# Last stage of a graph network kernel: each triangle of the adjacency stored whole, four wide blocks in place of seven

**Trace summary.** The page is one execution under the profiler, slowest core; times in us unless marked ns, Lnnn a source line. Parts: engine busy times, 40 slices in busy tenths (PEclk is TensorE's granted clock), DMA queues, the critical chain, the costliest instruction groups (busy, mean ns, idle before and its releaser), DMA issues.

```text
span 1449.5 us, 25740 instructions
## 1 busy us (share of the span) xinstructions
PE 1262.6 (87%) x8325; PEld 956.0 (66%) x8325; DVE 975.3 (67%) x2837; ACT 868.7 (60%) x1715; POOL 370.2 (26%) x547
## 2 busy tenths in 40 slices
PE   7985688999999999999998668989898979769997
PEld 3663566667666666676666426877677768439997
DVE  4553467776767767767676527888788979565554
ACT  1330477666776776676776327655765667656663
POOL 0000012221222222222221202221222155425553
PEclk9996799999999999999999889999999989889999
DMA  8001332122222211222220000000000000000111
GB/s 233 13 1 27 80 77 65 50 55 53 59 65 65 60 50 50 52 56 58 58 59 1 1 7 1 1 1 1 0 0 0 0 1 1 0 1 16 31 31 44
DMA packets 47689, 51.54 MB, mean 36 GB/s; under 512 B 9031, under 2 KB 27646, under 8 KB 47614
## 3 DMA queue, kind: packets, MB, share of 16 engines
q1 hardware_dynamic: 47614, 50.59, 13.3%
HBM read 12.81 MB, written 4.19 MB: 12 GB/s over the span
## 4 chain that ended last, share of the span: by engine, by line
PE 63%; DVE 14%; ACT 11%; issue 6%; SPq 3%; POOL 2%; DMA 1%; DVEq 0%; ACTq 0%; POOLq 0%
PE bank L439 9%; PE bank L659 8%; PE bank L481 5%; PE bank L567 4%; PE bank L528 3%; PE bank L781 3%; PE bank L547 3%; PE bank L682 3%; SPq L394 3%; PE bank L683 2%; PE bank L684 2%; PE bank L636 2%; PE bank L745 2%; PE bank L746 2%; ACT arena L898 2%
## 5 line engine op out<-in xcount | busy, mean ns | idle before, releaser
L439 PEld LDWEIGHTS bank<-ident,arena 128*128 128x128 f32 x1488 | 184.5, 146 | 133.9 <-issue 80.9
L439 PE MATMUL bank<-ident,arena 128*128 128x128 f32 x1488 | 230.7, 284 | 46.6 <-POOL arena L1484 9.0
L1165 DVE CUSTOM_DVE_ANT_0 arena<-bank,maskb 128x512 f32<-128x512 f32 x256 | 171.5, 685 | 102.5 <-PE bank L547 102.3
L846 ACT ACTIVATE arena<-arena,negmax 128x512 f32<-128x512 f32 x256 | 183.6, 717 | 62.5 <-DVE negmax L1165 61.6
L547 PE MATMUL bank<-Ks,Qs 128*128 128x512 f32 x256 | 141.4, 554 | 25.3 <-ACT arena L851 13.2
L898 ACT ACTIVATE arena<-bank,lbias 128x512 f32<-128x512 f32 (+1 forms) x252 | 148.0, 635 | 24.3 <-PE bank L693 15.3
L659 PE MATMUL bank<-adjT,arena 128*128 128x512 f32 x256 | 132.9, 620 | 14.5 <-DVE arena L1244 14.5
L1415 POOL TENSOR_SCALAR vpe<-mv 128x4 f32<-128x4 f32 x64 | 16.9, 264 | 456.1 <-DVE mv L1113 456.1
L682 PE MATMUL bank<-rounded,Qs 128*128 128x512 f32 (+1 forms) x252 | 99.3, 394 | 33.4 <-DVE ag L1251 33.2
L1459 POOL CAST rounded<-H 128x512 fp32r (+1 forms) x72 | 65.9, 923 | 237.2 <-DVE H L1276 128.7
L683 PE MATMUL bank<-ag,Qs 128*128 128x512 f32 (+1 forms) x252 | 95.3, 378 | 0.0
(11 more groups left out here) (285 smaller groups left out, 3079.9 us busy)
## 6 DMA issues: line engine op xcount, KB each, us to landing
Qs<-q_high SPq DMA_DIRECT2D x128, 64.0 KB, 2.0
Ks<-k_high SPq DMA_DIRECT2D x128, 64.0 KB, 2.0
Qs<-q_low SPq DMA_DIRECT2D x128, 64.0 KB, 2.0
Ks<-k_low SPq DMA_DIRECT2D x128, 64.0 KB, 2.0
arena<-in_x SPq DMA_DIRECT2D x16, 256.0 KB, 2.8
out<-arena SPq DMA_DIRECT2D x16, 256.0 KB, 2.3
arena<-in_adj SPq DMA_DIRECT2D x1, 1024.0 KB, 5.2
W<-in_L_gnn_W SPq DMA_DIRECT2D x2, 128.0 KB, 2.2
```

What stands on the lines that cost most here:

```text
L439: ins = tr(dst[:, t * P:(t + 1) * P], src(t), ident[:])
L846: go(prob[n % 4], prob[n % 4], ACT.Exp, bias=negmax[p][:, n:n + 1], scale=-1.0, accum_out=sums[p][:, n:n + 1]).then_inc(s["probs_ready"], 1)
L1165: v.tensor_tensor_reduce(out=prob[n % 4], in0=bank[n % 4][:, :], in1=maskb[:, tasks[n][0], :], scale=1.0, scalar=3.0e38, op0=ALU.add, op1= ...
```

**Old kernel.**

| | us |
|---|---|
| time, median of 3 runs (lowest, highest) | 1452.79 (1452.75, 1453.57) |
| the profiled execution's own time | 1451.23 |
| its span in the profile | 1449.5 |
| TensorE busy in the span | 1262.6 (87%) |
| VectorE busy | 975.3 (67%) |
| ScalarE busy | 868.7 (60%) |
| GpSimd busy | 370.2 (26%) |

**Task.**

```python
adj_0 = jnp.diag(jnp.diagonal(adj))
adj_1 = jnp.triu(adj, k=1)
adj_2 = jnp.tril(adj, k=-1)
h = jnp.einsum('bjf,kfo->kbjo', x, W)
out = jnp.einsum('ij,bjo->bio', adj_0, h[0]) + jnp.einsum('ij,bjo->bio', adj_1, h[1]) + jnp.einsum('ij,bjo->bio', adj_2, h[2])
return out + bias[None, None, :]
...
x = _layernorm(x + _L3_gnn_ref(x, L3_gnn_W, adj, L3_gnn_bias), axis=-1)
```

**Change tried.** Both triangles are stored whole, 0 outside them, each in a high and a low part: the upper one in `Qs`, the lower one in `Lh` (which lies where `maskb` was, no longer in use then) and `ag`. For each tile of 128 source nodes one block then runs from the edge of the matrix to the end of the diagonal block: 128, 256, 384 and 512 columns. GpSimd makes them from `adjT` by a select, a rounding copy and a subtraction for each of the eight blocks.

```diff
         adjT = sb("adjT", [P, NT, N])
+        with nc.sbuf_tensor("Lh", [P, NT, N], F32R) as Lh:
+            pass
         maskb = sb("maskb", [P, NT, N])
...
-        adj_high, adj_low = Qs
+        up_high, up_low = Qs
+        lo_high, lo_low = Lh, ag
         diag_tiles = tiles(19)
-        adj_blocks = ag[:, :, :].rearrange("p a (t d) -> p a t d", t=NT)
-        above, below = (slice(2 * n, 2 * n + 2) for n in range(2))
...
-        triangles = arena[:, 20, 0:2 * P].rearrange("p (a d) -> p a d", a=2)
+        triangle = [arena[:, 10 + p, :] for p in range(2)]
...
                     for t in reversed(range(NT)):
-                        if t > 0:
-                            three_passes(bank[2][:, 0:t * P], x % 2, t, adj_high[:, t, 0:t * P], adj_low[:, t, 0:t * P], t == NT - 1)
-                        ins = three_passes(bank[2][:, t * P:(t + 1) * P], x % 2, t, adj_blocks[:, 0, t, :], adj_blocks[:, 1, t, :], False)
+                        cut = slice(0, (t + 1) * P)
+                        ins = three_passes(bank[2][:, cut], x % 2, t, up_high[:, t, cut], up_low[:, t, cut], t == NT - 1)
                     ins.then_inc(s["e_up"], 1)
                     if x >= 1:
                         pe.wait_ge(s["e_loF"], x)
                     for t in range(NT):
-                        if t < NT - 1:
-                            three_passes(bank[3][:, (t + 1) * P:N], x % 2, t, adj_high[:, t, (t + 1) * P:N], adj_low[:, t, (t + 1) * P:N], t == 0)
-                        ins = three_passes(bank[3][:, t * P:(t + 1) * P], x % 2, t, adj_blocks[:, 2, t, :], adj_blocks[:, 3, t, :], False)
+                        cut = slice(t * P, N)
+                        ins = three_passes(bank[3][:, cut], x % 2, t, lo_high[:, t, cut], lo_low[:, t, cut], t == 0)
                     ins.then_inc(s["e_lo"], 1)
...
-                    for k, sign in enumerate((1, -1)):
-                        g.affine_select(out=triangles[:, k, :], in_=ones[:], compare_op=ALU.is_gt, fill=0.0, base=0,
-                                        pattern=[[-sign, P]], channel_multiplier=sign)
...
-                    for t in range(NT):
-                        made(g.tensor_copy(adj_high[:, t, :], adjT[:, t, :]))
-                    for t in range(NT):
-                        made(g.tensor_tensor(adj_low[:, t, :], adjT[:, t, :], adj_high[:, t, :].bitcast(F32), ALU.subtract))
-                    for k, place in enumerate((above, below)):
-                        for part, whole in enumerate((adj_high, adj_low)):
-                            for t in range(NT):
-                                ins = g.tensor_tensor(adj_blocks[:, place, t, :][:, part, :], whole[:, t, t * P:(t + 1) * P].bitcast(F32),
-                                                      triangles[:, k, :], ALU.mult)
+                    for t in range(NT):
+                        for k, (high, low, cut) in enumerate(((up_high, up_low, slice(0, (t + 1) * P)), (lo_high, lo_low, slice(t * P, N)))):
+                            w = cut.stop - cut.start
+                            made(g.affine_select(out=triangle[k][:, 0:w], in_=adjT[:, t, cut], compare_op=ALU.is_gt, fill=0.0,
+                                                 base=(0 if k else t * P), pattern=[[1 if k else -1, w]], channel_multiplier=-1 if k else 1))
+                            made(g.tensor_copy(high[:, t, cut], triangle[k][:, 0:w]))
+                            ins = g.tensor_tensor(low[:, t, cut], triangle[k][:, 0:w], high[:, t, cut].bitcast(F32), ALU.subtract)
                     ins.then_inc(s["split_ready"], 1)
```

**Forecast.** TensorE alone was taken to bound the last stage: 1.4 us less per batch, 22.5 us over 16 batches, less 1 us for seams, gave 1431.5 us, range 1428.5 to 1437.

**Outcome.** Run time went down by 1.5%.

| | before, us | after, us |
|---|---|---|
| time, median (lowest, highest; 4 runs each) | 1453.18 (1452.75, 1454.72) | 1431.84 (1427.34, 1436.65) |
| ratio to before, 95% interval | | 0.9852 (0.9818 to 0.9886) |
| span of the profiled execution | 1449.5 | 1434.9 |
| TensorE busy, matmuls | 1262.6 (8325) | 1246.5 (8037) |
| last stage, first activation of L955 (after: L954) to the end | 157.2 | 139.4 |

The kernel is faster by 1.5%. The last stage alone is 17.8 us shorter; the spans differ by only 14.6 us, because in this profiled run the last stage began 3.3 us later than in the one of before (1295.6 against 1292.3), a lag that comes from the stages ahead of it.

A forecast was written before the change was run, and what follows sets the result against it.

The forecast's parts named there:

- TensorE alone sets the pace: Last stage: TensorE, busy 17.00 of 17 us, was said to bound it; other engines need 5.5 us or less per batch.
- the new 7.3 us a batch: Last stage: predicted period after the change, still above ScalarE's 5.5 us, so nearly all the saving should be kept.
- 1 us off for seams: Last stage: 1 us taken off the 22.5 us saving for seams between groups.
- waits among the other engines may cost a little: Last stage: waits among ScalarE, VectorE and GpSimd might cost a little; no size given.
- The cost of 512 columns: Triangles' matmuls in the last stage: one of 512 columns was taken to cost 0.215 us, by subtracting record overlap.
- the saving per batch: Both triangles, last stage: 0.235 us less per pass and triangle, 1.4 us per batch, 22.5 us over 16 batches.
- Preparation off the path: GpSimd's preparation, before the last stage: somewhat more work on wide tiles, hidden by 18 us of slack.
- The fall that the prediction feared: Last stage: granted clock falls from 1.00 to 0.83, 16 periods take 140.7 us, not 138.7, time 1455; no separate chance given.

**Why the prediction was right, and which terms were off.**

**The main cause.** In the last stage of the kernel before, TensorE works without a gap and alone sets the pace, and a row of narrow matmuls, each with a load of 128 columns of weights, goes no faster than one in 0.11 us. Blocks of 128 columns pay that floor in full, and 256 columns cost no more than 0.12. Merging four 128-wide blocks into one of 512 exchanges 4 x 0.112 for 0.23 us, six times a batch (three passes in each of two triangles): the two triangles went from 5.07 to 3.78 us and the batch from 8.67 to 7.38. With the new storage kept and only the seven blocks put back, the triangles took 5.07 us again, the batch 8.67, and the kernel 0.9988 (0.9969 to 1.0008) of its time before. So storage and preparation have no part in the gain.

**It is the floor, not the number of instructions.** With the 512-wide block cut into two of 256 there are 6 more matmuls a batch, and a batch took only 0.05 us more. With the remaining 128-wide block cut into two of 64 there are 6 more as well, and a batch took 8.06 us in place of 7.38, 0.11 us for each (the 7.38 is that of the kernel with GpSimd's root moved ahead, to which this cut was added).

The records point to the load of the weights as the floor. In the run with 64-wide blocks a matmul could start 0.03 us after another, but the loads kept 0.11 us between their starts there too. By the Trainium skill, TensorE: Matmul & The Clock Gate, section on LDWEIGHTS, a load takes the columns of the weights over 1.2, 107 ns for 128; the 0.11 us between starts agrees. The load rows say how tight this was: they were busy 17.00 of 17 us before, and 7.12 of 7.38 after. By the Trainium skill, Perfetto Trace Analysis, section on identifying the most-contended engine, how close TensorE is to its peak is to be read from that share and from the share of peak arithmetic, and not from the matmuls' busy time; here the trace agrees as to the matmuls, whose share was full before and after, though a batch became 1.29 us shorter. No run here changed the width of the weights, so that the load is the floor is argued from these records and not shown by an experiment.

**TensorE alone sets the pace: right before the change, not quite after it.** The prediction compared the new 7.3 us a batch with ScalarE's 5.5 us of busy time and found the rest slack, with 1 us off for seams; that waits among the other engines may cost a little it said, but put no number on it. The weak step is that comparison: busy time bounds an engine, not a ring of waits. ScalarE and GpSimd, neither busy for more than 70% of the stretch, hand normalizations, copies and a root (the normalization's factor, made from the variance) round in 7.66 us, which lay hidden under 8.67 and came to stand above 7.38. TensorE ran at 7.38 for nine steps all the same, until the lead of the others was used up, and then waited 0.28 us in each of four. With the root put ahead of the biased copy in GpSimd's order every full step was 7.38 us and the stage took 136.5 us, in place of 139.4 and 138.9 in two profiles of the changed kernel. Of the 2.9 us to the first, 1.5 lie in the last steps and 0.9 in the filling of the pipeline, and 0.5 are the clock's, as said below: the ring and the order of GpSimd behind it cost 2.4 us. With one triangle alone made whole (8.01 us a batch) TensorE had even steps to the run-out, so there the ring cost nothing in them.

**The cost of 512 columns was taken too low.** The prediction got 0.215 us by subtracting an overlap from a group's mean of 378 ns; that group mixed in a narrower form. The pure form lasts 390 ns and its starts are 0.23 us apart. So the saving per batch was 1.29 us, not 1.4, and 20.6 us in 16 batches, not 22.5.

**Preparation off the path: right.** GpSimd's part took 16.4 us, where somewhat more than the 16.7 of before was expected, and ended 19 us ahead of the end of the stage that hides it.

**The clock.** The fall that the prediction feared did not come: the granted clock stayed at 1.00 (2.4 GHz) in the steady part with the wider blocks. The 0.83 that it took for a level is the mean of a stretch of 15 us (1240 to 1255 us of the kernel before), in which both levels, 1.00 and 0.50, occur. What did differ is the start of the stage: after an idle stretch of 4.43 us TensorE's first turns ran at 1.2 GHz in the first profile of the changed kernel (four in 1.10 us) and at 2.4 GHz in the second and in the kernel before (four in 0.63 us), and the filling was 21.1 and 20.7 us long. That is 0.5 us, and belongs to the profile and not to the change, since the same kernel shows both.

**The sum.** 20.6 us less 2.4 for the ring and 0.5 for the clock make 17.7; the stage got 17.8 us shorter (157.2 to 139.4). In the second profile, without the clock's 0.5, the sum is 18.2 and the stage got 18.3 us shorter (138.9). The forecast of 1431.5 us lies so near the measured 1431.84 in part by chance: it asked for 21.5 us in the stage, 3.7 more than the stage gave, and the medians of four runs each lay 21.3 us apart, since the stages ahead, which the change leaves alone, scatter by more than that difference. The interval of the ratio, 0.9818 to 0.9886, holds the stage's gain.

**What to carry to other kernels.**

Look at the distance between the starts of matmuls for each width: where 128 columns cost as much as 256, merging narrow blocks shortens the stage at once; here cutting 512 into 256 cost next to nothing (0.05 us for six cuts), while cutting 128 into 64 doubled its cost. Before counting on the whole gain of a shorter bottleneck, add up the longest ring of waits among the other engines, queue order included, and not only their busy shares. A ring that is slower by a little may show only after many batches, when its lead is gone. Where a group's mean says "(+1 forms)", take the pure form.

**What the hardware showed that was not expected.**

Nearly all the difference between the profiles arises in the first 870 us, ahead of the recurrent stage. In the eight profiles of this study the last stage began between 1283.6 and 1295.6 us, and the recurrent stage, some 420 us earlier, between 863.2 and 874.5; from its first matmul to the last stage's start it was 420.4 to 421.4 us in each. So the length of a stage, read from one profile, can tell a difference of 1 us (the same kernel gave 139.4 and 138.9), where the intervals of the ratios above are some 3 to 5 us wide to either side.
